# Expert stage of a fused attention and mixture-of-experts block: the second product from rounded parts with stationary weights

**Trace summary.** The page is one execution under the profiler, slowest core; times in us unless marked ns, Lnnn a source line. Parts: engine busy times, 40 slices in busy tenths (PEclk is TensorE's granted clock), DMA queues, the critical chain, the costliest instruction groups (busy, mean ns, idle before and its releaser), DMA issues.

```text
span 1589.1 us, 35004 instructions
## 1 busy us (share of the span) xinstructions
PE 1486.4 (94%) x10596; PEld 1181.2 (74%) x10596; DVE 1053.2 (66%) x4391; ACT 1071.5 (67%) x2890; POOL 303.4 (19%) x360
## 2 busy tenths in 40 slices
PE   2888898888799999999999999999899999999995
PEld 1666666666577777777777777777689998999995
DVE  2888988888677777777877777777514424442444
ACT  1888888888688777787877787778544434443442
POOL 3011001102333332222322332333300000000000
PEclk7899999999899999999999999999999999999998
DMA  4544443445200000000000000000000000000000
GB/s 90 61 52 51 45 55 50 48 54 117 74 1 1 0 0 0 0 0 0 0 0 0 0 0 0 0 0 1 1 1 7 0 7 7 7 0 7 7 7 7
DMA packets 45128, 30.08 MB, mean 19 GB/s; under 512 B 2412, under 2 KB 42662, under 8 KB 45094
## 3 DMA queue, kind: packets, MB, share of 16 engines
q1 hardware_dynamic: 45094, 29.67, 12.4%
HBM read 21.27 MB, written 8.39 MB: 19 GB/s over the span
## 4 chain that ended last, share of the span: by engine, by line
PE 35%; issue 34%; POOL 12%; DVE 7%; DMA 6%; ACT 3%; SPq 2%; POOLq 1%; DVEq 0%; ACTq 0%
PE bank L729 14%; PE bank L717 11%; POOL shared L317 11%; DMA work<-qk_parts 5%; PE bank L466 2%; ACT shared L809 2%; PE bank L481 2%; PE bank L456 2%; DVE nmax L1037 2%; SPq L241 2%; DMA qk_parts<-shared 1%; DVE bst L970 1%; DVE hTres L1010 1%; ACT hTres L788 1%; PE bank L501 1%
## 5 line engine op out<-in xcount | busy, mean ns | idle before, releaser
L949 ACT ACTIVATE work<-bank,vcols 128x512 f32<-128x512 f32 x256 | 172.4, 688 | 209.7 <-PE bank L717 207.8
L317 POOL TENSOR_TENSOR shared<-shared,rblk 128x384 f32<-128x384 f32 x256 | 211.9, 828 | 516.4 <-DVE rblk L1139 516.4
L809 ACT ACTIVATE shared<-bank,nmax 128x256 f32<-128x256 f32 x512 | 216.1, 486 | 41.4 <-DVE nmax L1037 40.5
L729 PEld LDWEIGHTS bank<-w_sb,work 128*128 128x128 f32 x2048 | 237.2, 192 | 5.1
L729 PE MATMUL bank<-w_sb,work 128*128 128x128 f32 x2048 | 237.6, 275 | 0.0
L1230 DVE SCALAR_TENSOR_TENSOR acc<-bank,gch,acc 128x128 f32<-128x128 f32 x224 | 63.1, 344 | 237.5 <-PE bank L729 237.1
L1037 DVE TENSOR_REDUCE nmax<-bank 128x2 f32<-128x512 f32 x256 | 174.7, 683 | 54.9 <-PE bank L456 54.6
L466 PE MATMUL bank<-ident,shared 128*128 128x128 f32 x1024 | 164.3, 285 | 9.8 <-ACT hTres L788 9.4
L1144 DVE COPY shared<-bank 128x384 f32<-128x384 f32 x256 | 140.3, 548 | 32.9 <-PE bank L612 32.1
L876 ACT ACTIVATE shared<-shared,nmax 128x128 f32<-128x128 f32 x256 | 102.7, 401 | 74.7 <-DVE nmax L1132 73.1
L603 PE MATMUL bank<-kpair,qTs 128*128 128x256 f32 x512 | 152.9, 380 | 0.0
(11 more groups left out here) (157 smaller groups left out, 2886.3 us busy)
## 6 DMA issues: line engine op xcount, KB each, us to landing
work<-qk_parts SPq DMA_DIRECT2D x192, 64.0 KB
qk_parts<-shared SPq DMA_DIRECT2D x16, 384.0 KB, 2.5
xres<-in_L_attn_x SPq DMA_DIRECT2D x4, 512.0 KB, 5.6
fin<-in_L_ffn_w SPq DMA_DIRECT2D x8, 256.0 KB, 2.6
out<-fin SPq DMA_DIRECT2D x8, 256.0 KB, 2.3
wq_sb<-in_L_ffn_Wq SPq DMA_DIRECT2D x1, 512.0 KB
wk_sb<-in_L_ffn_Wk SPq DMA_DIRECT2D x1, 512.0 KB
wv_sb<-in_L_ffn_Wv SPq DMA_DIRECT2D x1, 512.0 KB
```

The lines of the kernel that those rows point to most:

```text
L317: nc.gpsimd.tensor_tensor(pr, pr, rblk[:, p % 2, t, :].unsqueeze(2).broadcast_to([P, 3, P]), ALU.mult).then_inc(b_pn, 1)
L729: last = nc.tensor.matmul(EB[e % 2][:, i * P:(i + 1) * P], hid[:, e % 2, c, i * P:(i + 1) * P], w2_sb[:, e * FC + c, :], start=(c == 0), s ...
L809: last = nc.scalar.activation(prob[:, k % 4, i, :], SB[score_bank(k)][:, i * S:(i + 1) * S], ACT.Exp, bias=nmax[:, k % 4, i:i + 1], scale=1.0)
L949: nc.scalar.activation(hid[:, e % 2, c, :], HB[c][:, :], ACT.Gelu_apprx_tanh, bias=vcols[:, R_B1 + e * FC + c:R_B1 + e * FC + c + 1], scal ...
```

**Old kernel.**

| what | value |
|---|---|
| time, median of 3 executions | 1587.68 us (1578.72 to 1589.3) |
| span of the profiled execution | 1589.1 us |
| busy TensorE, ScalarE, VectorE, GpSimd | 94%, 67%, 66%, 19% of the span |
| first matmul of the expert stage starts | 1152.2 us |
| last matmul of the expert stage ends | 1573.1 us |

**Task.**

```python
h = layernorm(out, ln_g, ln_b)                                # 4096 rows of 128
gate = softmax(h @ gate_w + gate_b, axis=-1)                  # 8 gates for each row
hid = gelu(einsum('bsd,edf->bsef', h, w1) + b1)               # 8 experts, 128 -> 512
exp_out = einsum('bsef,efd->bsed', hid, w2) + b2              # 512 -> 128
moe = einsum('bse,bsed->bsd', gate, exp_out)
return layernorm(moe, ln_g, ln_b)                             # then x + layernorm(...)
```

**Patch.**

- The second product is computed as the first one was: w2 and the activations are split into a rounded part and a remainder (fp32r), w2 is stationary, and 12 matmuls of 512 columns give a transposed result, with rows of x along the free dimension.
- The activations are split by three engines: of four pieces per expert GpSimd makes both parts of one; ScalarE makes the rounded part and VectorE the remainder of three.
- The gates are written to DRAM and read back spread over all partitions. VectorE adds b2 and multiplies by the gate in one pass over the PSUM bank; GpSimd adds the result to the sum. The products by which b2 was added, and the transposes of the gates, are gone.
- The sum of a chunk is transposed on TensorE (four transposes), and its norms are computed in four pieces between the next chunk's experts 2 to 5.
- w1 and w2 are loaded and split one expert per batch of the first stage. Before, w1 was split between the first and the second stage.
- The loops of the expert stage, and those of the first stage on the sync engine and on GpSimd, are unrolled.

```diff
 # TensorE
-            def c_down(ch, e):
-                pe.wait_ge(c_hid, ch * (NE * FC) + (e + 1) * FC)
...
-                for i in range(CT):
-                    for c in range(FC):
-                        last = nc.tensor.matmul(EB[e % 2][:, i * P:(i + 1) * P], hid[:, e % 2, c, i * P:(i + 1) * P],
-                                                w2_sb[:, e * FC + c, :], start=(c == 0), stop=(c == FC - 1))
-                last.then_inc(c_e, 1)
...
-                        for i in range(CT):
-                            last = nc.tensor.transpose(GT[0:NE, i * P:(i + 1) * P], gch[:, i, :], ident[:, :])
...
-                        for i in range(CT):
-                            last = nc.tensor.matmul(GB[:, i * P:(i + 1) * P], gT[:, i * P:(i + 1) * P], b2_sb[:, :],
-                                                    start=True, stop=True)
+            def c_down(s):
+                e = s % NE
+                pe.wait_ge(c_lo_p, s + 1)
+                pe.wait_ge(c_lo_v, (s + 1) * (FC - 1))
+                if s >= 2:
+                    pe.wait_ge(c_gate, s - 1)
+                for c in range(FC):
+                    for i, (w, h) in enumerate(((w2_hi, hid_hi), (w2_hi, hid_lo), (w2_lo, hid_hi))):
+                        last = nc.tensor.matmul(EB[s % 2][:, :], w[:, e * FC + c, :], h[:, s % 2, c, :],
+                                                start=(c == 0 and i == 0), stop=(c == FC - 1 and i == 2))
+                last.then_inc(c_e, 1)
+            def c_turn(ch):
+                pe.wait_ge(c_acc, added(ch * NE + NE - 1))
...
+                    last = nc.tensor.transpose(TR[:, i * P:(i + 1) * P], acc[:, i * P:(i + 1) * P], ident[:, :])
+                last.then_inc(c_tr, 1)
+            for s in range(NCH * NE):
+                c_up(s)
+                if s >= 1:
+                    c_down(s - 1)
+                if s % NE == 1 and s > NE:
+                    c_turn(s // NE - 1)
 # ScalarE
+            def c_gelu_of(s, c):
+                act.wait_ge(c_h, s * FC + c + 1)
...
+                nc.scalar.activation(hid[:, s % 2, c, :], HB[c][:, :], ACT.Gelu_apprx_tanh,
+                                     bias=vcols[:, b1_at:b1_at + 1], scale=1.0).then_inc(c_gelu, 1)
+            def c_high(s, c):
+                act.wait_ge(c_gelu, s * FC + c + 1)
...
+                nc.scalar.copy(hid_hi[:, s % 2, c, :], hid[:, s % 2, c, :]).then_inc(c_hi, 1)
+            for s in range(NCH * NE):
+                for c in range(FC):
+                    c_gelu_of(s, c)
+                    if c >= 2:
+                        c_high(s, c - 1)
+                c_high(s, FC - 1)
 # GpSimd
+            for n in range(NB):
+                split(n, n < 2)
+                expert_weights(n)
...
+            def c_parts(s):
+                pool.wait_ge(c_gelu, s * FC + 1)
...
+                nc.gpsimd.tensor_tensor(hid_hi[:, s % 2, 0, :], hid[:, s % 2, 0, :], one[:, :].broadcast_to([P, CW]),
+                                        ALU.mult).then_inc(c_hi_p, 1)
+                pool.wait_ge(c_hi_p, s + 1)
+                nc.gpsimd.tensor_tensor(hid_lo[:, s % 2, 0, :], hid[:, s % 2, 0, :], hid_hi[:, s % 2, 0, :],
+                                        ALU.subtract).then_inc(c_lo_p, 1)
+            def c_add(s):
+                pool.wait_ge(c_gate, s + 1)
...
+                nc.gpsimd.tensor_tensor(acc[:, :], acc[:, :], tmpg[:, s % 2, :], ALU.add).then_inc(c_acc, 1)
+            for s in range(NCH * NE):
+                c_parts(s)
+                if s >= 1 and (s - 1) % NE >= 1:
+                    c_add(s - 1)
+                if s % NE == 3 and s // NE + 1 < NCH:
+                    c_split(s // NE + 1)
 # VectorE
+            def c_low(s, c):
+                dve.wait_ge(c_hi, s * (FC - 1) + c)
...
+                nc.vector.tensor_tensor(hid_lo[:, s % 2, c, :], hid[:, s % 2, c, :], hid_hi[:, s % 2, c, :].bitcast(F32),
+                                        ALU.subtract).then_inc(c_lo_v, 1)
+            def c_gated(s):
+                ch, e = s // NE, s % NE
+                dve.wait_ge(c_e, s + 1)
+                dve.wait_ge(s_gb[e], 16 * (ch + 1))
...
+                nc.vector.scalar_tensor_tensor(dst, EB[s % 2][:, :], vcols[:, R_B2 + e:R_B2 + e + 1], gB[:, e, :],
+                                               ALU.add, ALU.mult).then_inc(c_gate, 1)
+            for s in range(NCH * NE):
+                for c in range(1, FC):
+                    c_low(s, c)
+                if s >= 1:
+                    c_gated(s - 1)
+                if s > NE and 2 <= s % NE <= 5:
+                    c_tail(s // NE - 1, s % NE - 2)
+            c_gated(NCH * NE - 1)
+            for step in range(4):
+                c_tail(NCH - 1, step)
 # sync engine
+            for n in range(NB):
+                stack(n, n % 2, n < 2)
+                expert_weights(n)
```

More of the change, by code:

```diff
@@ L61, in sb, with over @@
             return ctx.enter_context(nc.sbuf_tensor(name, shape, dt))
+        def over(name, at, shape, dt):
+            return nc.alloc_sbuf_tensor_at(name, shape, dt, offset=at)
         def sem(name):
@@ L73, in sandwich_kernel @@
         wout_sb = sb("wout_sb", [P, E])
[L74 to L77, removed]
+        wqkvo_at = (nc.sbuf_base + 31) // 32 * 32
+        wqkvo = sb("wqkvo", [P, 4 * H2 * D2])
+        wq_sb, wk_sb, wv_sb = (wqkvo[:, i * H2 * D2:(i + 1) * H2 * D2] for i in range(3))
+        wo_sb = wqkvo[:, 3 * H2 * D2:].rearrange("p (k e) -> p k e", e=E)
         gw_sb = sb("gw_sb", [P, NE])
@@ L164, in sandwich_kernel @@
         hid = work[:, 0:2 * FC * CW].rearrange("p (a c t) -> p a c t", a=2, c=FC)
-        acc = sb("acc", [P, CT, P])
-        gch = sb("gch", [P, CT, NE])
-        gT = sb("gT", [P, CW])
-        fin = sb("fin", [P, 2, CT, P])
[L169 to L175, removed]
+        gB = work[:, STK // 2:STK // 2 + NE * CW].rearrange("p (e t) -> p e t", e=NE)
+        hid_hi = over("hid_hi", wqkvo_at, [P, 2, FC, CW], F32R)
+        hid_lo = over("hid_lo", shared_at, [P, 2, FC, CW], F32R)
+        tmpg = rr[:, :, :, :].rearrange("p a b s -> p a (b s)")
+        acc = sb("acc", [P, CW])
+        fin = sb("fin", [P, 2, CT, P])
+        nrm = sq[:, :, :].rearrange("p a s -> p (a s)").rearrange("p (i d) -> p i d", i=CT)
+        hc_hi = sb("hc_hi", [P, 2, CW], F32R)
+        hc_lo = sb("hc_lo", [P, 2, CW], F32R)
+        s_x, s_wa, s_wb, s_vec, s_out = (sem(n) for n in ("s_x", "s_wa", "s_wb", "s_vec", "s_out"))
         s_vz, s_const, s_zero, s_vcol_ps, s_spread, s_nat_ps, s_nat = (
@@ L198, in sandwich_kernel, with added @@
         s_w1 = [sem(f"s_w1_{i}") for i in range(2)]
-        w_hi, w_lo, c_x_in, c_x_hi, c_x = (sem(n) for n in ("w_hi", "w_lo", "c_x_in", "c_x_hi", "c_x"))
-        c_h, c_hid, c_e, c_acc, c_g, c_gT_ps, c_gT, c_gb, c_link, c_fin = (
-            sem("c_" + n) for n in ("h", "hid", "e", "acc", "g", "gT_ps", "gT", "gb", "link", "fin"))
+        s_gd = sem("s_gd")
+        gates_dram = nc.dram_tensor("gates_t", [NE, NT * P], F32, kind="Internal").ap()
+        s_gb = [sem(f"s_gb_{e}") for e in range(NE)]
+        w_hi, w_lo, c_x_hi, c_x = (sem(n) for n in ("w_hi", "w_lo", "c_x_hi", "c_x"))
+        c_h, c_gelu, c_hi_p, c_hi, c_lo_v, c_lo_p, c_e, c_gate, c_acc, c_tr, c_tr_out, c_link, c_fin = (
+            sem("c_" + n) for n in ("h", "gelu", "hi_p", "hi", "lo_v", "lo_p", "e", "gate", "acc", "tr", "tr_out", "link", "fin"))
+        def added(s):
+            return s // NE * (NE - 1) + s % NE
         block = ctx.enter_context(nc.Block())
@@ L213, in _ @@
         def _(sp):
-            sp.wait_ge(s_vz, 3)
+            sp.wait_ge(s_vz, 1)
             n = NT // XQ
@@ L241, in stack @@
                         sp.dma_start(both[r * D1:(r + 1) * D1, a, :, :], src).then_inc(a_stk, 16)
[L243 to L249, removed]
-                sp.dma_start(w_sb, w).then_inc(s_wb, 16)
@@ L251, in _ @@
-            sp.dma_start(wo_sb[:, :, :], Wo.rearrange("(k p) e -> p k e", p=P)).then_inc(s_wb, 16)
-            for e in range(NE):
[L253 to L262, removed]
@@ L263, in _, with expert_weights @@
-            sp.wait_ge(s_out, 16 * (NCH + 1))
+            def expert_weights(n):
+                if n >= 2:
+                    sp.wait_ge(w_lo, n - 1)
+                if n < NE:
+                    src = w1[n]
+                    dst = fin[:, n % 2, :, :].rearrange("p i d -> p (i d)")
+                else:
+                    src = w2[n - NE].rearrange("(c f) d -> f c d", f=P)
+                    dst = fin[:, n % 2, :, :]
+                sp.dma_start(dst, src).then_inc(s_w1[n % 2], 16)
@@ new lines, in _, with gates_out @@
+            for n in range(NB):
+                stack(n, n % 2, n < 2)
+                expert_weights(n)
+            for w_sb, w in ((wq_sb, Wq), (wk_sb, Wk), (wv_sb, Wv), (gw_sb[:, :], gate_w)):
+                sp.dma_start(w_sb, w).then_inc(s_wb, 16)
+            sp.dma_start(wo_sb, Wo.rearrange("(k p) e -> p k e", p=P)).then_inc(s_wb, 16)
```

(164 more changed lines are left out.)

58 lines of the change are left out of this document (14 added, 44 removed).

**Forecast.** TensorE, busy for all 50.00 us of an expert-stage stretch, sets the pace; 38 to 45 us from second products plus 6 from b2 and transposes save 44 to 51, giving 1540 us, 8 in 10 between 1525 and 1562.

**After the run.** Slower: a run takes 22.9% more time than it did.

The changed kernel takes 1947.99 us (median; 1942.64 to 1952.75) against 1583.47 us of the kernel before in the same comparison: a ratio of 1.2291, 95% interval 1.2256 to 1.2327. It is 23% slower. The profiled execution spans 1944.5 us against 1589.1.

The account below looks back on a forecast made before the run.

Parts of the forecast that it names:

- the sum: Expert stage, TensorE: second products save 38 to 45 us, b2 product and gate transposes another 6, together 44 to 51.
- what stands against the gain: Costs set against the saving: a longer last chunk, about 2 us, and w1 and w2 split in the first stage.
- a longer last chunk: End of the expert stage: an addition and a transpose ahead of the last norms, about 2 us.
- the weights' new place: First stage: w1 and w2 split between its batches, a few us at its start.
- the second product would cost TensorE no more than the first: Expert stage: second product costs at most 2.89 us instead of 3.49, saving 0.60 to 0.7 us per expert.
- the added passes fit into the step: Expert stage, step about 5.7 us: ScalarE 4.8, VectorE 2.8 plus at most 2 for norms, GpSimd 3.8.
- an eighth of a chunk's norms: VectorE's norms work counted per expert step, at most 2 us; spread over four steps, should not hold TensorE.
- The rival named in the prediction: Expert stage: GpSimd's passes double while VectorE is busy, step 7.6 us, time near 1660; slower by over 1% given 0.07.

**Why the prediction was wrong.**

The prediction was 1540 us, between 1525 and 1562, with a chance of 0.87 that the change makes the kernel faster; measured were 1948 us, 23% slower.

**The main cause was not in the sum at all.** The list of what stands against the gain held a longer last chunk and the weights' new place, together a few microseconds. The step of the prediction that failed is this: it put at nothing, without a reason, the stores that turn the gates through DRAM, two transfers of 1024 packets of 4 bytes in each batch of the second stage. Of the 355 us by which the profiled execution is longer, they cost 323 in that stage, which is untouched in its arithmetic and went from 735.1 to 1057.8 us, and 11 more at the start of the expert stage. With one store of 128 rows of 1 KB after the stage instead, and everything else of the change kept, it took 735.0 us and the kernel 1613.37. With the stores alone added to the kernel before, that kernel took 1872.83 us, a ratio of 1.18. With the changed kernel's stores in packets of 32 bytes at the same points, the stage took 733.9 us, and in the kernel before, with as many 4-byte packets added as loads from DRAM, 735.2. So it is the 4-byte writes into DRAM that stall the engines, 21.5 us in each batch (323 over 15 batches), though a batch's carry only 8 KB. Why they do so stays open.

**That the second product would cost TensorE no more than the first was right**, and the gain was larger than forecast. The product takes 2.86 us. With one store of the gates, and GpSimd's passes cut to 8 of 512 columns, a step took 5.64 us (5.7 were forecast) and the expert stage 361.0 instead of 420.6: 60 us less, where the sum had 44 to 51. The sum read one step at 6.4 us; the mean before was 420.6 / 64 = 6.57.

**That the added passes fit into the step was wrong too.** The prediction took pass times from the expert stage before, where GpSimd worked 2.6 us of 50, and counted 4.8 us of VectorE (with an eighth of a chunk's norms) and 3.8 of GpSimd in a step of 5.7; a chunk's norms, spread over four steps, were not to hold TensorE. Two things were wrong in it. The passes are longer side by side: VectorE's subtraction took 1.11 us instead of 0.69, its small passes up to 1.05 instead of 0.34, and GpSimd's 1.29, 1.46 and 1.35 instead of 1.04 to 1.27. In the expert stage VectorE was busy for 364 us with the gates stored once, and for 248 with the same 630 instructions when GpSimd's passes were cut. And an eighth of the norms is a mean over eight steps, while the change puts a quarter of them into each of four: with the gates stored once, three steps beside a chunk's norms took 23.9 us, with VectorE busy for 23.3, and three steps without norms 17.1 (GpSimd also splits the next chunk's input beside the norms). Over all steps that made 6.50 us (416.1 / 64), and 55 of the 60 us were given back. How they divide between VectorE's longer passes, the norms and the wait for GpSimd's own work was not shown. The rival named in the prediction, GpSimd at twice its time and a step of 7.6 us, had the right pair of engines, but GpSimd's split passes grew by 15 to 24% and VectorE's subtraction by 60%; and it would not have reached the measured time, since it was priced at 1660 us.

The Trainium skill, page "SBUF — State Buffer", section "Who interferes with whom", says that a VectorE instruction with two SBUF inputs, or a `tensor_scalar` in a two-port mode, contends with a GpSimd instruction that reads SBUF, and that one with at most one SBUF input, outside those modes, does not. The traces agree: the subtraction of two SBUF tiles went from 0.69 to 1.11 us and the normalization from SBUF to SBUF from 0.34 to 1.05, while the gating pass with one SBUF tile stayed at 0.74 and the normalization from PSUM at 0.40. Whether the normalization ran in a two-port mode no trace shows.

**The weights' new place was mis-sized.** The prediction gave it a few microseconds at the start. It cost 23 us: the second stage began at 440.5 us instead of 417.1, because in every batch GpSimd waits for the weights' transfer, 20 us, before it makes the next batch's parts. With the weights split after those parts, in the kernel with one store of the gates, the second stage began at 410.7 us instead of 448.2 and the kernel fell from 1613.37 to 1586.47 us. It is then level with the kernel before (0.9991, interval 0.997 to 1.0011), which is what is left of the change when VectorE and GpSimd give its gain back.

**The longer last chunk was sized well**: 2 us were forecast, 2.7 measured behind the last product.

**What to carry to other kernels.**

Count the packets of every transfer that a change adds, and price a transposing store by what its writes do to the whole core, not by its bytes: here 8 KB a batch in 4-byte writes to DRAM cost 21.5 us, and 32-byte writes of the same data nothing. Take the time of a pass that moves to GpSimd or VectorE from a stretch in which both work at once, and count work that stands in some steps only in those steps, not as a mean over all. And where an in-order engine gets side work, put it behind what the next stage waits for, above all if the side work itself waits for a transfer.

**What the runs showed of the hardware.**

- 4-byte writes into DRAM stalled engines that use neither the transfer nor its data. With 2048 packets of 4 bytes stored in each batch, TensorE's busy time fell to 218 of 300 us and its mean granted clock to 0.84; with as many loaded, it stayed busy for 300 at 1.00. The waits of the stall are named "issue" and "remote", so the profile does not show what the engines lacked. The Trainium skill, page "Runtime: NRT & Kernel Launch", section "Instruction fetch mechanics", says that a taken branch to a page that is not loaded makes an engine wait for a fetch. The stage is a loop on the four compute engines, but the traces speak against that wait: they list packets of instructions by themselves, and in the changed kernel there are none between 527 and 1422 us, where 14 pairs of stores are issued. This is the only queue of that stretch (kind, packets, MB, share of the transfer engines' time):

```profile
q1 hardware_dynamic: 29111, 0.12, 1.8%
```

- Other transfers beside these stores are held up as well. By the packet records, packets of 16 KB of instructions that began at the end of a pair of 4-byte stores took 11.0 and 18.7 us in the changed kernel and 9.5 in the kernel before with the stores added; with the stores in packets of 32 bytes all such packets took 0.9 to 2.0.
- Size, number and place of the writes were not told apart: the 4-byte packets went to eight rows 16 KB apart, so that neighbours came from different partitions, and the 32-byte packets, an eighth as many, to one block of 4 KB.
- The Trainium skill, page "DMA: Bandwidth & Descriptors", says under "Rules for kernel authors" that a strided last dimension becomes one descriptor per element, and that it should be made contiguous. The trace agrees: 2080 packets for a pair of stores of 4 KB, and 288 with the contiguous form. The same page's "Specifications" names 512 bytes as the size below which a transfer is read, changed and written back. Here 32-byte stores and 4-byte loads lie below it, and the stage stayed at 734 and 735 us, so being below that size was not enough for the harm.
- Part of the cost of a stall comes after its end. After one of 12.6 us TensorE's eight matmuls of the values took 1.55 us at a granted clock of 0.50, the lower of its two levels (1.2 GHz); ahead of it such eight took 0.87 at 1.00 (2.4 GHz).
